# An adaLN block with MoE on one NeuronCore: constant rows by transfer, and flag, v copies and second-batch sums in another order

## Chip, cores and metric

One core of one Trainium2 chip runs the whole program. The metric is the device time of an execution in microseconds; the kernel before was run three times for its median, and one more execution was profiled.

## What is computed

The reference, cut to its steps (b = 2 batches, t = 1024 tokens, e = 128, 16 heads of 8, 8 experts of 512 hidden units with room for 256 tokens each):

```python
sa, ca, ga, sb, cb, gb = (silu(c) @ wmod).reshape(2, 6, 1, 128)    # per batch; ga, gb kept off zero
h = layernorm(x) * (1 + ca) + sa
k, q, v = h @ Wk, h @ Wq, h @ Wv                                   # 16 heads of 8
k, q = layernorm_per_head(k), layernorm_per_head(q)
attn = softmax(causal(q @ k.T / sqrt(8)))
x = x + ga * ((attn @ v) @ Wo + bo)
h = layernorm(x) * (1 + cb) + sb
gate, expert = top1(softmax(h @ router_w))                         # over all 2048 tokens, capacity 256
x = x + gb * gate * (relu(h[expert] @ w1 + b1) @ w2 + b2)
```

## The kernel before

There is no scheduler. The order on each of the five engines is written out by hand, one block per engine, with semaphores between them. Three parts follow one another.

**The lead-in** (the change is all in here). Token statistics of batch 0 (DVE: `tile_stats`, `tile_moments`; ACT: `token_std`, a square root; DVE: reciprocal, L833), normalised tokens `xn`, transposed by PE, scaled into `hT` by ACT (`modulate`), and projected by PE to q and k (`project_qk`, four pieces of 512 columns) and v (`project_v`). Each of the four q/k pieces of a batch then goes through: `square` (ACT), `sums` over each head's 8 values (DVE, L869), `head_std` (ACT, one for two pieces), `rstds` (DVE reciprocal, L876), `scaled` (DVE, L879, into `qkn`). PE turns the pieces (`turn_qk`), ACT applies weight and bias (`affine`, into `qkf`). The eight squares of both batches share two buffers, and the means of the projections are taken out of the weights, so no mean is computed here.

Scores are computed in bf16 with full accuracy: q and k are each split into three bf16 parts (first: DVE cast L903, with the rest by subtraction L904; second: ACT `second`; third: POOL, L566), and DMAs interleave six products of parts into rows n = 0 to 5 of every 8 of `stack[b]` (SP's and POOL's `stack_part`, L397, 128 KB each; SP sends 20 of them for batch 0, POOL 4). Rows 6 and 7 of every 8 are constants: 0 on the q side and 1 on the k side. In the general case rows 6, 7 of q hold a shift, the negated row maximum.

Whether that is needed is decided by a flag: a bound on the scores from the layernorm weights. DVE multiplies the weight rows (`bprod`, L823 to L831), ACT takes a root (L704), DVE ends the bound and compares it (L907 to L916, seven one-element operations, each waiting for the one before). SP, PE and DVE then read the word into a register (`read_flag`, L388) and branch over the block `maxima`, some hundreds of instructions, which these inputs do not need.

The copies of v out of PSUM (`copy_v`, ACT, L673) fill `vz`. PE's `modulation_rows` (L1366) computes the modulation vectors of both batches as rows, into the banks `psV` and `psM`; DVE copies them (L1185). PSUM has eight banks: three pairs `psS`, and `psV`, `psM`. `psN` is the first bank of `psS[2]`, `psO[1]` the second.

**The attention loop.** 144 units of 4 blocks of 128x128 scores: PE `scores(n)` (L1435), ACT exponential (L734), POOL masks the diagonal blocks (L587), PE `values(n)` (L1467). PE runs four units ahead. Beside it run the splitting of batch 1, the projection by Wo, the router, the scatter to experts and the transfers of expert weights. `scores(0)` writes `psS[2]`, `scores(1)` `psS[0]`, `scores(2)` `psS[1]`; the last two wait for `q_n`, the count of `scaled` pieces. `stack_there` makes an engine wait for the transfers into `stack[b]`.

**The experts.** 16 units of two matrix products with relu, scattered into the output.

At the start POOL writes constants: `ident`, `e8`, `zeros`, `onesb`, then the whole of `stack[0]` by two memsets of 128x4096 words (L531, L533), `spare` (one row of zeros and one of ones), parts of `vz`, and later `mask`. `stack[1]` gets its constant rows by four DMAs out of `spare` (L451), issued by SP after its part transfers of batch 0. `xn` of batch 1 is computed by POOL (L552).

Of the kernel before, what the change touches and what calls it, by code (L numbers as in the profile page):

```python
# [27 lines left out]
BF16_ONES = 1.0 + 0x3F80 / 2.0 ** 23  # L28


def adaln_block(nc, x, Wk, Wq, Wv, Wo, bo, kln_w, kln_b, qln_w, qln_b,
# [133 lines left out]
    with ExitStack() as ctx:  # L165
# [242 lines left out]
        def _(sp):  # L408
# [17 lines left out]

            def stack_shift(b):
# [4 lines left out]
            sp.wait_ge(k_st[0], 2)  # L432
# [15 lines left out]
            sp.wait_ge(k_sp, 2)  # L448
            for a in range(2):
                for n in range(TERMS, ROWS):  # L450
                    sp.dma_start(stack[1][n:P:ROWS, a, :, :].rearrange("p h (r t) -> p (h r) t", t=512),  # L451
                                 spare[n:P:ROWS, a:a + 1, :].to_broadcast([P // ROWS, 2 * NP, 512])
                                 ).then_inc(k_st[1], 16)
# [58 lines left out]
        def _(pool):  # L512
            chain = [0]

            def link(ins):
# [43 lines left out]
            link(nc.gpsimd.memset(mask[:, :], 0.0))  # L559
            nc.gpsimd.affine_select(out=mask[:, T - P:T], in_=mask[:, T - P:T], compare_op=ALU.is_ge, fill=NEG,  # L560
                                    base=0, pattern=[[-1, P]], channel_multiplier=1).then_inc(v_set, 1)

# [36 lines left out]
            pool.wait_ge(k_st[0], 2)  # L599
            for half in range(2):  # L600
                third_parts(half)
                for a in range(2):
                    pool.wait_ge(q_3, 2 * half + a + 1)
                    stack_part(pool, 0, half, a, 2, st_g[half])
            for t in range(mask_units(), TT):
# [13 lines left out]
        def _(act):  # L619
# [1030 lines left out]
```

## Time and profile before

| | us |
|---|---|
| median of 3 runs | 246.61 |
| lowest, highest | 245.99, 248.48 |
| the profiled execution, its own time | 247.68 |
| its span, first to last instruction | 245.9 |
| busy: PE, DVE, ACT, POOL | 205.7, 150.0, 176.2, 121.2 |

Times in rows count from the start of the span; 1.7 us of the profiled execution lie outside it. A row of the timeline has start, duration, engine, line, operation, output<-inputs, shapes and count; in brackets stands how long the engine had been idle before and whose result ended that. PEclk is the granted clock of TensorE as a share of its upper level of 2.4 GHz; 0.50 is the lower level, 1.2 GHz.

### The profile page before, as it was taken

To read this page: it belongs to the slowest core of one execution; us is meant where nothing else is said; L and a number is where in the kernel's file an instruction comes from. 1 tells how busy PE (TensorE), PEld (TensorE's weight loads), DVE (VectorE), ACT (ScalarE), POOL (GpSimd) and SP (SyncE) were. 2 spreads that over 40 slices of the span, in tenths; PEclk is the share of its full clock that TensorE was granted. 3 is DMA by queue.
4 is the path that set the end of the run, shared out by engine and by line. 5 is a ranking of instruction groups with operands and counts; after the bars stand their busy time and mean duration, and the time that the engine had idled before them with its cause. 6 is when DMAs were issued, how large, how long until landed. Compare 5 with 4: busy or idle time off the path is not lost.

```text
span 245.9 us, 7303 instructions
## 1 busy us (share of the span) xinstructions
PE 205.7 (84%) x2818; PEld 133.2 (54%) x2818; DVE 150.0 (61%) x531; ACT 176.2 (72%) x247; POOL 121.2 (49%) x199
## 2 busy tenths in 40 slices
PE   7399781489899999999599989999989638999970
PEld 2168660134543534443156567667756527999960
DVE  3998898781768487320013965755472556999860
ACT  2256574499988999999689989899989623444420
POOL 8907556066810515156546653263343210777783
PEclk9958997569999999999979999999999956999996
DMA  5500059983223565001112232233230052253332
GB/s 152 139 1 0 3 152 243 235 153 129 88 91 105 161 180 161 3 4 49 46 56 77 67 111 57 76 111 109 67 113 25 5 144 76 73 74 33 32 35 22
DMA packets 26973, 21.25 MB, mean 86 GB/s; under 512 B 2718, under 2 KB 25263, under 8 KB 26932
## 3 DMA queue, kind: packets, MB, share of 16 engines
q1 hardware_dynamic: 23924, 18.17, 27.0%
q0 software_dynamic: 3008, 2.54, 6.5%
q8 instruction: 26, 0.43, 0.7%
q14 instruction: 15, 0.12, 0.2%
HBM read 8.13 MB, written 5.34 MB: 55 GB/s over the span
## 4 chain that ended last, share of the span: by engine, by line
PE 60%; DVE 21%; ACT 9%; issue 5%; DMA 2%; POOL 1%; POOLq 1%; DVEq 0%; SPq 0%; ACTq 0%
PE psV L1467 22%; PE psS L1435 11%; ACT pbuf L734 8%; PE psS L1560 6%; PE psM L1613 3%; PE psS L1613 3%; PE psM L1501 2%; DVE silu L817 2%; PE psM L1506 2%; PE psS L1310 2%; PE psM L1511 2%; PE psM L1481 2%; DMA xt<-in_L_attn_x 2%; DVE var L869 1%; DVE qkn L879 1%
## 5 line engine op out<-in xcount | busy, mean ns | idle before, releaser
L734 ACT ACTIVATE pbuf<-psS 128x1024 f32<-128x1024 f32 x144 | 135.0, 1060 | 12.4 <-PE psS L1435 11.5
L587 POOL TENSOR_SCALAR_AFFINE_SELECT pbuf<-pbuf 128x256 f32<-128x256 f32 x128 | 53.8, 441 | 79.8 <-ACT pbuf L734 77.2
L1467 PE MATMUL psV<-pbuf,vz 128*18 128x128 f32 (+1 forms) x1760 | 78.5, 312 | 2.8 <-ACT pbuf L734 2.1
L1467 PEld LDWEIGHTS psV<-pbuf,vz 128*18 128x18 f32 x1760 | 45.5, 98 | 27.6 <-issue 16.1
L1435 PE MATMUL psS<-stack 64*128 64x256 bf16 (+3 forms) x480 | 49.9, 306 | 6.0 <-DVE qkn L879 3.0
L1435 PEld LDWEIGHTS psS<-stack 64*128 64x128 bf16 x480 | 17.4, 95 | 33.9 <-ACT pbuf L734 18.1
L611 POOL DMA_INDIRECT out<-sq,back x16 | 24.8, 1550 | 6.3 <-issue 3.8
L754 ACT ACTIVATE qkn<-psS,b1c 128x128 f32<-128x128 f32 x32 | 10.0, 364 | 16.5 <-PE psS L1560 16.4
L1024 DVE COPY ots<-psV 128x512 f32<-128x512 f32 x8 | 5.5, 690 | 24.8 <-PE psV L1467 24.8
L1560 PE MATMUL psS<-xeT,stack 128*128 128x128 f32 x128 | 18.5, 291 | 0.1
L573 POOL DMA_INDIRECT dispatched<-h,slot x14 | 13.8, 989 | 9.3 <-DVE slot L1147 5.7
L1560 PEld LDWEIGHTS psS<-xeT,stack 128*128 128x128 f32 x128 | 16.9, 206 | 0.6 <-DVE xeT L1177 0.6
L1082 DVE COPY attnT<-psM 128x512 f32<-128x512 f32 (+1 forms) x10 | 5.8, 584 | 10.9 <-PE psM L1501 10.9
L1260 DVE TENSOR_SCALAR qkn<-psS,b1c 128x128 f32<-128x128 f32 x32 | 9.7, 342 | 1.0 <-PE psS L1560 0.2
L552 POOL TENSOR_SCALAR xn<-xt,mv,nw 128x128 f32<-128x128 f32 x8 | 6.2, 787 | 7.4 <-DVE nw L803 7.4
L869 DVE TENSOR_REDUCE var<-sq 128x64 f32<-128x512 f32 x8 | 8.3, 1075 | 1.5 <-DVE flag L916 0.9
L1613 PE MATMUL psS<-stack,qkn 128*128 128x128 f32 x64 | 8.5, 276 | 0.8 <-DVE qkn L1260 0.8
L1276 PE MATMUL psS<-warmth 128*128 128x512 bf16 x21 | 7.8, 535 | 1.5 <-DVE warmth L807 1.5
L625 ACT ACTIVATE nw<-mv,epsc 128x8 f32<-128x8 f32 (+1 forms) x3 | 0.9, 299 | 11.3 <-DVE mv L787 11.3
L782 DVE BATCH_NORM_STATS2 bst<-xt 128x6 f32<-128x128 f32 x32 | 6.9, 280 | 3.1 <-DMA xt<-in_L_attn_x 2.9
L1310 PE MATMUL psS<-wqk,hT 128*128 128x256 f32 x32 | 8.6, 422 | 0.2 <-ACT hT L649 0.2
L1613 PE MATMUL psM<-stack,qkn 128*128 128x128 f32 x64 | 8.5, 276 | 0.0
(212 smaller groups left out, 287.2 us busy)
## 6 DMA issues: line engine op xcount, KB each, us to landing
stack<-parts SPq DMA_DIRECT2D x44, 128.0 KB, 2.6
stack<-in_L_ffn_w SPq DMA_DIRECT2D x32, 128.0 KB
dispatched<-zeros SPq DMA_DIRECT2D x8, 132.0 KB, 1.7
dispatched_last<-zeros SPq DMA_DIRECT2D x8, 132.0 KB, 1.9
xe<-dispatched SPq DMA_DIRECT2D x4, 264.0 KB, 4.2
xt<-in_L_attn_x SPq DMA_DIRECT2D x2, 512.0 KB, 4.1
stack<-spare SPq DMA_DIRECT2D x4, 256.0 KB, 6.3
out<-xt SPq DMA_DIRECT2D x3, 256.0 KB, 2.5
```

Of the source, the lines that this page charges most:

```text
L573: nc.gpsimd.indirect_dma_start(out=(xl_dram if stage == STAGES - 1 else xs_dram)[:, :], out_offset=bass.IndirectOffsetOnAxis(ap=slot[:, t: ...
L587: ins = nc.gpsimd.affine_select(out=v, in_=v, compare_op=ALU.is_ge, fill=0.0, base=0, pattern=[[0, 2], [1, P]], channel_multiplier=-1)
L611: nc.gpsimd.indirect_dma_start(out=out_rows, out_offset=bass.IndirectOffsetOnAxis(ap=back[:, half, e:e + 1], axis=0), in_=ye[:, n % NY, :] ...
L734: nc.scalar.activation(pbuf[n % NPB][:, :, :], psS[(n + 2) % NPS][:, :, :], ACT.Exp).then_inc(s_exp, 1)
L754: ins = nc.scalar.activation(hid[:, n % 2, f, :], psS[n % 2][:, 0, P * f:P * f + P], ACT.Relu, bias=b1c[:, f, e:e + 1])
L869: V.tensor_reduce(var[:, n, :].rearrange("p (c h) -> p c h", h=NP), sq[:, n % 2, :].rearrange("p (c s h) -> p c h s", s=HD, h=NP), AX.X, A ...
L1260: ins = V.tensor_scalar(hid[:, n % 2, f, :], psS[n % 2][:, 1, P * (f - 2):P * (f - 1)], b1c[:, f, e:e + 1], 0.0, ALU.add, ALU.max)
L1310: ins = T_.matmul(dst[:, 256 * t:256 * t + 256], hT[:, at:at + P], wqk[:, :, :].rearrange("p a d -> p (a d)"), start=True, stop=True)
L1435: ins = T_.matmul(psS[(n + 2) % NPS][:, g, P * k:P * k + w], stack[b][rows, 1, p, j * P:j * P + P], stack[b][rows, 0, p, i * P:i * P + w], ...
L1467: ins = T_.matmul(psV[r0:r0 + 2 * VW, c[0] * P:(c[0] + len(c)) * P], vz[:, b * NT + j, p // 4, p % 2 * 2 + g, z:z + 2 * VW], src[:, at[0]: ...
L1560: ins = T_.matmul(psS[n % 2][:, f // 2, P * (f % 2):P * (f % 2) + P], w1s[:, e, P * f:P * f + P], xeT[:, n % 2, :], start=True, stop=True)
L1613: ins = T_.matmul((psN, psM)[n % 2][:, 0:D], hid[:, n % 2, f, :], w2s[:, e, D * f:D * f + D], start=(f == 0), stop=(f == FC - 1))
```

## The change

- POOL's two memsets of `stack[0]` go. SP issues `stack_fill(0)`, the four transfers that batch 1 has had (256 KB each), right after its last input. `stack_there` now waits for the fills of either batch.
- The memset and select of `mask` move on POOL behind the third parts of batch 0.
- The last four row products of the flag (`bprod` 4:6, its absolute value and two reductions) move on DVE from ahead of the first reciprocal to behind the second batch's statistics; ACT's root moves ahead of `head_std(0, 0)`.
- The seven flag operations move on DVE from behind the splitting of batch 0 to behind `sums(0, 3)`.
- Batch 1's four sums now run in a row, then reciprocals and scaling. ACT copies v between `square(1, 3)` and both `head_std(1, ...)`; `second(3)` and `square(1, 2)` change places.
- The second half of batch 1's v goes to `psO[1]` and not to `psM`. So `modulation_rows(1)` waits for the fourth `affine`, not for the copies of v, and `scores(0)` for both halves of v.
- PE turns the first q/k of batch 0 between the two halves of batch 1's `xn`.

```diff
@@ stack_there
             engine.wait_ge(st_d[b][half], 16 * STACK_DMAS[b])
+            engine.wait_ge(k_st[b], 16 * 2 * (ROWS - TERMS))
             if b == 0:
                 engine.wait_ge(st_g[half], 16 * ON_POOL)
-            else:
-                engine.wait_ge(k_st[1], 16 * 2 * (ROWS - TERMS))
@@ SP
+            def stack_fill(b):
+                for a in range(2):
+                    for n in range(TERMS, ROWS):
+                        sp.dma_start(stack[b][n:P:ROWS, a, :, :].rearrange("p h (r t) -> p (h r) t", t=512),
+                                     spare[n:P:ROWS, a:a + 1, :].to_broadcast([P // ROWS, 2 * NP, 512])
+                                     ).then_inc(k_st[b], 16)
+
+            sp.wait_ge(k_sp, 2)
+            stack_fill(0)
...
-            sp.wait_ge(k_st[0], 2)
...
+            stack_fill(1)
@@ POOL
-            nc.gpsimd.memset(stack[0][:, 1, :, :].rearrange("p h t -> p (h t)").bitcast(F32),
-                             BF16_ONES).then_inc(k_st[0], 1)
-            nc.gpsimd.memset(stack[0][:, 0, :, :].rearrange("p h t -> p (h t)").bitcast(F32), 0.0).then_inc(k_st[0], 1)
...
-            pool.wait_ge(k_st[0], 2)
@@ ACT
                 square(0, n)
+            act.wait_ge(c_bs, 1)
+            nc.scalar.activation(bsum[:, 4:6], bsum[:, 2:4], ACT.Sqrt).then_inc(c_bq, 1)
             head_std(0, 0)
             square(0, 3)
-            act.wait_ge(c_bs, 1)
-            nc.scalar.activation(bsum[:, 4:6], bsum[:, 2:4], ACT.Sqrt).then_inc(c_bq, 1)
...
             second(2)
+            square(1, 2)
             second(3)
-            square(1, 2)
+            square(1, 3)
+            copy_v(1, (psN, psO[1]))
             head_std(1, 0)
-            square(1, 3)
-            copy_v(1, (psN, psM))
             head_std(1, 1)
@@ DVE
-            normalised(0)
...
+            for n in range(3):
+                sums(0, n)
+            rstds(0, 0)
+            for n in range(2):
+                scaled(n)
+            sums(0, 3)
             dve.wait_ge(c_bs, 1)
...
             V.tensor_scalar(flag[:, :], bsum[:, 6:7], 1.0, None, ALU.add).then_inc(c_fl, 1)
+            rstds(0, 1)
+            for n in range(2, 4):
+                scaled(n)
...
-            normalised(1)
+            for n in range(4):
+                sums(1, n)
+            dve.wait_ge(q_T, 4)
+            for half in range(2):
+                rstds(1, half)
+                for n in range(2 * half, 2 * half + 2):
+                    scaled(n)
@@ PE
+            turn_second(0)
             pe.wait_ge(q_n, 2)
             turn_qk(0)
+            turn_second(1)
...
+            pe.wait_ge(q_f, 3)
             for half in range(2):
-                pe.wait_ge(q_f, 3 + half)
-                project_v((psN, psM)[half], 4 * half).then_inc(v_mm, 1)
+                project_v((psN, psO[1])[half], 4 * half).then_inc(v_mm, 1)
...
                 if b:
-                    pe.wait_ge(v_cp, 4)
+                    pe.wait_ge(q_f, 4)
...
                 if n == 0:
-                    pe.wait_ge(v_cp, 3)
+                    pe.wait_ge(v_cp, 4)
```

What this does to the order of two engines, first on DVE from the second statistics of the lead-in to the first split. Before:

```order
L863 RECIPROCAL nw<-nw 128x8
L803 SCALAR_TENSOR_TENSOR nw<-mv,nw 128x8
L869 TENSOR_REDUCE var<-sq 128x64 x3
L876 RECIPROCAL rstd<-std 128x128
L879 TENSOR_TENSOR qkn<-psS,rstd 128x512 x2
L869 TENSOR_REDUCE var<-sq 128x64
L876 RECIPROCAL rstd<-std 128x128
L879 TENSOR_TENSOR qkn<-psS,rstd 128x512 x2
```

And the same place on DVE in the changed kernel, up to the first of the flag's operations:

```order
L855 RECIPROCAL nw<-nw 128x8
L800 SCALAR_TENSOR_TENSOR nw<-mv,nw 128x8
L857 TENSOR_TENSOR bprod<-bprod 1x16
L858 SCALAR_TENSOR_TENSOR bprod<-bprod 1x8
L860 TENSOR_REDUCE bsum<-bprod 1x1
L861 TENSOR_REDUCE bsum<-bprod 1x3
L866 TENSOR_REDUCE var<-sq 128x64 x3
L873 RECIPROCAL rstd<-std 128x128
L876 TENSOR_TENSOR qkn<-psS,rstd 128x512 x2
L866 TENSOR_REDUCE var<-sq 128x64
L889 SCALAR_TENSOR_TENSOR bsum<-bsum 1x1
```

Four products and, after the fourth sum (L866), the flag (L889 and six more) have come in between; the second reciprocal follows them.

Next on DVE the end of the flag and batch 1's normalisation. Before:

```order
L915 TENSOR_SCALAR bsum<-bsum 1x1
L916 TENSOR_SCALAR flag<-bsum 1x1
L388 TENSOR_LOAD flag
L869 TENSOR_REDUCE var<-sq 128x64 x3
L876 RECIPROCAL rstd<-std 128x128
L879 TENSOR_TENSOR qkn<-psS,rstd 128x512 x2
L869 TENSOR_REDUCE var<-sq 128x64
L876 RECIPROCAL rstd<-std 128x128
L879 TENSOR_TENSOR qkn<-psS,rstd 128x512 x2
```

And the same place on DVE in the changed kernel:

```order
L906 CAST parts<-qkf 128x512
L907 TENSOR_TENSOR pbuf<-qkf,parts 128x512
L387 TENSOR_LOAD flag
L866 TENSOR_REDUCE var<-sq 128x64 x4
L873 RECIPROCAL rstd<-std 128x128
L876 TENSOR_TENSOR qkn<-psS,rstd 128x512 x2
L873 RECIPROCAL rstd<-std 128x128
L876 TENSOR_TENSOR qkn<-psS,rstd 128x512 x2
```

The read of the flag (TENSOR_LOAD) now follows the last split at once, and the fourth sum stands ahead of the first reciprocal.

Last on PE, from batch 1's v to the branch, with the semaphores waited for. Before:

```order
L1317 MATMUL psM<-wv,hT 128x128 [waits q_f]
L1317 MATMUL psM<-wv,hT 128x128 x3
L1366 MATMUL psV<-wm,silub 128x512 [waits c_sb]
L1366 MATMUL psM<-wm,silub 128x512 [waits v_cp,c_sb]
L388 TENSOR_LOAD flag [waits c_fl]
L1536 COMPARE_AND_BRANCH
```

And the same place on PE in the changed kernel:

```order
L1314 MATMUL psS<-wv,hT 128x128 x7
L1367 MATMUL psV<-wm,silub 128x512 [waits c_sb]
L1367 MATMUL psM<-wm,silub 128x512 [waits q_f,c_sb]
L387 TENSOR_LOAD flag [waits c_fl]
L1537 COMPARE_AND_BRANCH
```

The instructions are the same; the second modulation product waits for `q_f`, the affines, where it waited for `v_cp`, the copies of v.

## Rows read from the trace of the kernel before

**Rows 1.** Windows: engines' busy us, granted clock, DMA share, GB/s, in three stretches
```profile
13.00:20.00 7.00, 6.83 (x23) 4.86 (x23) 6.15 (x43) 4.14 (x9) 0.14 (x1) 0.51 0.00 1
...
42.00:48.20 6.20, 3.19 (x8) 0.98 (x9) 5.43 (x8) 1.89 (x3) 0.00 (x0) 0.50 0.96 235
...
54.00:195.00 141.00, 131.96 (x2348) 75.91 (x2342) 69.84 (x266) 130.90 (x144) 62.15 (x132) 0.99 0.28 83
```

**Rows 2.** Timeline, 4.5 to 13.95 us: POOL's constants, DVE and ACT
```profile
6.06 3.50 POOL L533 MEMSET stack<- 128x4096 f32 x1
...
7.08 5.13 DVE L817 TENSOR_SCALAR silu<-silu 128x2 f32<-128x2 f32 x1
...
8.36 0.20 ACT L628 ACTIVATE warm<-epsc 128x1 f32<-128x1 f32 x1
...
11.90 0.28 POOL L540 TENSOR_SCALAR_AFFINE_SELECT upper<-onesb 128x128 bf16<-128x128 bf16 x1
...
13.19 0.30 ACT L625 ACTIVATE nw<-mv,epsc 128x8 f32<-128x8 f32 x1 [4.62 <-DVE mv L787]
...
13.46 0.16 DVE L827 TENSOR_TENSOR bprod<-bprod 1x16 f32<-1x16 f32 x1
...
13.90 0.18 DVE L833 RECIPROCAL nw<-nw 128x8 f32<-128x8 f32 x1
```

**Rows 3.** Timeline, 19 to 30 us: POOL's tokens, DVE around batch 0's normalisation
```profile
19.86 6.25 POOL L552 TENSOR_SCALAR xn<-xt,mv,nw 128x128 f32<-128x128 f32 x8 [7.37 <-DVE nw L803]
20.30 3.11 DVE L869 TENSOR_REDUCE var<-sq 128x64 f32<-128x512 f32 x3 [0.54 <-ACT sq L656]
...
27.48 0.95 DVE L876 RECIPROCAL rstd<-std 128x128 f32<-128x128 f32 x1 [0.88 <-ACT std L664]
...
29.67 0.41 DVE L903 CAST parts<-qkf 128x512 bf16<-128x512 f32 x1
```

**Rows 4.** DVE's timeline, 33 to 38 us, and the group of POOL's L566
```profile
33.92 1.12 DVE L907 SCALAR_TENSOR_TENSOR bsum<-bsum 1x1 f32<-1x1 f32 x1
...
36.54 0.14 DVE L915 TENSOR_SCALAR bsum<-bsum 1x1 f32<-1x1 f32 x1
36.72 0.14 DVE L916 TENSOR_SCALAR flag<-bsum 1x1 int32<-1x1 f32 x1
37.81 1.08 DVE L869 TENSOR_REDUCE var<-sq 128x64 f32<-128x512 f32 x1 [0.94 <-DVE flag L916]
...
L566 POOL TENSOR_TENSOR parts<-res,parts x2: 1149/1380/1612, 33.4 to 35.0; 128x512 bf16<-128x512 f32 x2
```

**Rows 5.** Timeline, 40 to 54 us: v copies, second modulation product, first scores, first exponentials
```profile
40.68 0.67 ACT L673 ACTIVATE vz<-psS 128x256 f32<-128x256 f32 x2
...
42.04 2.04 PE L1366 MATMUL psM<-wm,silub 128*128 128x512 f32 x2 [5.91 <-ACT vz L673]
44.02 0.60 PE L1435 MATMUL psS<-stack 64*128 64x512 bf16 x1
...
45.45 1.29 DVE L879 TENSOR_TENSOR qkn<-psS,rstd 128x512 f32<-128x512 f32 x2
...
47.59 1.46 PE L1435 MATMUL psS<-stack 64*128 64x512 bf16 x7 [2.96 <-DVE qkn L879]
...
48.23 5.66 ACT L734 ACTIVATE pbuf<-psS 128x1024 f32<-128x1024 f32 x6 [2.28 <-PE psS L1435]
```

**Rows 6.** Transfers: landing of `xt` and `spare` (page, medians), SP's last twelve parts, batch 1's fills
```profile
xt<-in_L_attn_x SPq DMA_DIRECT2D x2, 512.0 KB, 4.1
stack<-spare SPq DMA_DIRECT2D x4, 256.0 KB, 6.3
...
L397 SPq DMA_DIRECT2D stack<-parts x12: 597/600/916, 36.1 to 43.7; - x12
...
DMA to landing us min/median/max: 3.1/3.8/4.5
...
46.02 3.74 SPq L451 DMA_DIRECT2D stack<-spare  x4
```

More of the change, by code:

```diff
@@ L27 @@
 SAFE = 64.0
-BF16_ONES = 1.0 + 0x3F80 / 2.0 ** 23
 def adaln_block(nc, x, Wk, Wq, Wv, Wo, bo, kln_w, kln_b, qln_w, qln_b,
@@ L447, in _ @@
                          b2.rearrange("e d -> (e d)").partition_broadcast(P)).then_inc(l_b2, 16)
[L448 to L453, printed above, removed]
+            stack_fill(1)
             for e in range(E):
@@ L558, in _ @@
             ins.then_inc(c_sb, 1)
-            link(nc.gpsimd.memset(mask[:, :], 0.0))
-            nc.gpsimd.affine_select(out=mask[:, T - P:T], in_=mask[:, T - P:T], compare_op=ALU.is_ge, fill=NEG,
-                                    base=0, pattern=[[-1, P]], channel_multiplier=1).then_inc(v_set, 1)
             def third_parts(half):
@@ L604, in _ @@
                     stack_part(pool, 0, half, a, 2, st_g[half])
+            link(nc.gpsimd.memset(mask[:, :], 0.0))
+            nc.gpsimd.affine_select(out=mask[:, T - P:T], in_=mask[:, T - P:T], compare_op=ALU.is_ge, fill=NEG,
+                                    base=0, pattern=[[-1, P]], channel_multiplier=1).then_inc(v_set, 1)
             for t in range(mask_units(), TT):
@@ L864, in _ @@
             offsets()
+            V.tensor_tensor(bprod[:, 4:6, :], bprod[:, 1:3, :], bprod[:, 1:3, :], ALU.mult)
+            link(V.scalar_tensor_tensor(out=bprod[:, 0, :], in0=bprod[:, 0, :], scalar=-1.0,
+                                        in1=bprod[:, 0, :], op0=ALU.mult, op1=ALU.max))
+            V.tensor_reduce(bsum[:, 0:1], bprod[:, 0, :], AX.X, ALU.max)
+            V.tensor_reduce(bsum[:, 1:4], bprod[:, 3:6, :], AX.X, ALU.add).then_inc(c_bs, 1)
             def sums(b, n):
@@ L883, in scaled @@
                         [P, 512 // (HD * NP), HD, NP]), ALU.mult).then_inc(q_n, 1)
-            def normalised(b):
-                for n in range(3):
-                    sums(b, n)
-                rstds(b, 0)
-                if b:
-                    dve.wait_ge(q_T, 4)
-                for n in range(2):
-                    scaled(n)
-                sums(b, 3)
-                rstds(b, 1)
-                for n in range(2, 4):
-                    scaled(n)
-            normalised(0)
-            for n in range(4):
-                half, a = divmod(n, 2)
-                dve.wait_ge(q_f, n + 1)
-                first = parts[:, a, 0, 512 * half:512 * half + 512]
-                link(V.tensor_copy(first, qkf[:, a, :]))
-                V.tensor_tensor(rest[n], qkf[:, a, :], first, ALU.subtract).then_inc(q_r, 1)
+            for n in range(3):
[4 more added lines that the diff above has]
+            sums(0, 3)
             dve.wait_ge(c_bs, 1)
@@ L916, in _ @@
             V.tensor_scalar(flag[:, :], bsum[:, 6:7], 1.0, None, ALU.add).then_inc(c_fl, 1)
+            rstds(0, 1)
+            for n in range(2, 4):
+                scaled(n)
+            for n in range(4):
+                half, a = divmod(n, 2)
+                dve.wait_ge(q_f, n + 1)
+                first = parts[:, a, 0, 512 * half:512 * half + 512]
+                link(V.tensor_copy(first, qkf[:, a, :]))
+                V.tensor_tensor(rest[n], qkf[:, a, :], first, ALU.subtract).then_inc(q_r, 1)
             def split(n):
@@ L1181, in _ @@
             general = read_flag(dve, flag, "general")
-            normalised(1)
+            for n in range(4):
+                sums(1, n)
[4 more added lines that the diff above has]
+                    scaled(n)
             for b in range(B):
@@ L1341, in _, with turn_second @@
             keep_warm(8, psM[:, :])
-            for half in range(2):
+            def turn_second(half):
                 pe.wait_ge(n_p, half + 1)
```

5 lines of the change are left out of this document (removed).

## The prediction

> **What bounds the kernel now.** I read the windows first: which stretches are full, and at which clock. From 54 to 195 us the attention loop keeps PE busy 131.96 of 141.00 us and ACT 130.90 [rows 1]. Nothing in that loop is changed, so a gain or a loss has to come from when it starts, 48.23 us, the first exponential on ACT [rows 5]. The 48 us ahead of it are one chain of small dependent steps. In the timeline the reader is to see three places there where an engine waits and not works. First, a 128x2 TENSOR_SCALAR on DVE (L817) takes 5.13 us; it begins while POOL writes a 128x4096 memset, and ends at 12.21, with POOL's select of `upper`, 11.90 + 0.28 us [rows 2]. Second, between the splitting of batch 0 and the sums of batch 1, DVE computes the one-word flag: from 33.92 to 36.86 us, of which L907, one element, takes 1.12 us beside POOL's L566, and reading the flag back costs 0.94 us more [rows 4]. Third, the first unit of scores has its first matmul at 44.02 us and the next one at 47.59, while ACT sits idle 2.28 us [rows 5]. DVE's last normalisation (L879, 45.45 + 1.29 = 46.74) ends just ahead, but unit 0 needs none of it.
>
> **Step 1, the two memsets go (3.50 us each; the second is shown in rows 2).** POOL then ends its constants at about 12.2 - 7.0 = 5.2 to 5.7 us, before L817 issues at 7.08. What does L817 then cost? Its nearest rows are one-element DVE operations without a neighbour on POOL, 0.14 us (L916) [rows 4]; I take 0.16, and its successors start 4.97 earlier. What is late next is ACT: its square-root table and warm-up end at 8.56 [rows 2], so the token deviations, 0.30 us, end at 8.88, and the reciprocal L833 starts at 8.90 in place of 13.90: 5.0 us earlier. Four of the eight row-product operations leave this place; they stood between the deviations' end (13.49) and 13.90, so without them nothing more is gained than is counted here. The inputs should be in: the second half of x is issued ahead of the fills and lands 4.1 us after its issue [rows 6], and DVE does 2.8 us of other work between the reciprocal and it. PE loses an idle stretch too; its clock was 0.51, the lower level, from 13 to 20 us after it had idled [rows 1], and now it should stay at the upper. The chain runs through DVE's statistics there, so I count that at nothing.
>
> The Trainium skill (SBUF — State Buffer, "SBUF: two separate sides") says that VectorE and GpSimd take a shared port pair as an exclusive lock, whoever is first holding it for the whole instruction. By that L817 would go on when the memset running at 7.08 ends, at 9.56, and last 2.5 us; the trace says 5.13, through six POOL instructions in a row. The gain of this step would be 2.5 by the page and is 5.0 by the row; the measurement decides.
>
> **Step 2, the four transfers.** SP issues four 256 KB fills after its last input, from 8.3 us, and no engine needs them before the scores. Batch 1's own four land in 6.3 us at the median [rows 6], under other traffic, so these are in by 20 us, while the part transfers follow the first split, after 26 (step 4). They cost nothing. Above: 2.2 us, the 6.3 of a fill less the 4.1 of x, if the second half of x were held as long as a fill.
>
> **Step 3, four row products after the second statistics.** They stood from 13.46 to 13.90, 0.44 us [rows 2]. They now come where DVE idles 0.54 us for ACT's square, from 19.76 to 20.30 [rows 3]. In the new schedule that is 14.7, and the products end at 15.15; ACT's deviation ends at 14.3 and its square, no longer held by a slow PE, 0.6 later, at 14.9. So they show 0.2 us, and the sums start at 15.15 against 20.30: 5.15 earlier. The bound above is the lock: POOL starts eight operations (L552, 6.25 us, 0.78 each) at 19.86, 0.1 us after DVE is free. If a two-input product comes too late it waits one of them (0.8) or all (6.25). The products are the next thing DVE issues, ahead of POOL by a hair, so I take nothing.
>
> **Step 4, the flag between the sums and the second deviations of batch 0.** Seven linked operations of 0.14, issued 0.18 apart (36.54 to 36.72), are 1.26 us [rows 4]. The idle there is 0.88 [rows 3]. Net 0.38: batch 0's splitting (L903, 29.67) starts 4.8 earlier, at 24.9. Below: 0, if ACT is late anyway; above: 0.8 for each of two operations that meet POOL, as L907 meets L566 now [rows 4].
>
> **Step 5, the flag leaves its old place.** From 33.92 to 37.81 are 3.89 us; the read, 0.94, stays [rows 4]. So 2.95 is gained, and the sums of batch 1 start 7.75 earlier, at 30.06.
>
> **Step 6, the other order of batch 1.** Now: 37.81 to 46.74 is 8.93 us. After: four sums at 1.0 each (3.11 for three, rows 3), to 34.1; ACT squares the fourth until 33.0, copies v until 34.3 (twice 0.67, rows 5) and its deviation ends at 34.7, so DVE waits 0.6; then twice a reciprocal of 0.95 [rows 3] and two products, 1.29 [rows 5], 4.5 us, to 39.2. That is 0.1 to 0.2 worse than now: 7.55 earlier at the end of normalisation.
>
> **Step 7, v and the modulation rows in other banks.** Now PE's second modulation product waits for the copies of v (5.91 us idle, 42.04), and after it come flag, branch and unit 0 at 44.02 [rows 5]. In the new order it only waits for the fourth affine, so it runs right behind v at 31.1, and the branch is passed by 33.1. Unit 0 then wants the v copies (34.3) and the first half's parts. Of these SP issues ten; the last of them is the second of the twelve of rows 6, 36.1 + 0.6, and lands 3.8 later, 40.6; 4.8 earlier that is 35.8.
> What follows is the piece no row settles: the 3.57 us between the two matmuls of unit 0. No semaphore stands between them; PE had jumped over a large untaken block, at a DMA share of 0.96 [rows 1], so I take it to be waiting for its code. If that wait starts with the branch, it is over by 36.7, and the third exponential is limited by the last normalisation: 39.2 + 0.7 = 39.9 against 48.23 + 2 x 0.94 = 50.1, a gain of 10.2. If it starts at the first matmul, 35.8, it ends at 39.4, and the third exponential starts at 41.9: 8.2. I take 9.4, between them, nearer the first since a jump comes once.
> The Trainium skill (Runtime: NRT & Kernel Launch, "Instruction fetch mechanics") says a taken branch whose target is outside the window held forces a fetch by DMA before execution goes on. That would put the start at the branch, and give the 10.2.
>
> **Sum.** The loop starts 9.4 us earlier, and nothing in it or behind it changes. The profiled execution took 247.68 with a span of 245.9; it would take 238.3, the median of the runs, 246.61, becomes 237.2. A measurement here tells about 1% from nothing, 2.5 us.
>
> **Rivals.**
> (a) *The lock at the moved products.* POOL's eight operations hold it without a gap, as the memsets did: DVE stands until 14.86 + 6.25 = 21.1, and 6.0 of the 9.4 are gone: 243.2. For: L817 outlasted six instructions. Against: L907 ended at the border of two POOL operations (L566, 1.61 long from 33.41) [rows 4], and the order of issue.
> (b) *The code comes later.* The branch now falls into the middle of the part transfers. If the fetch waits until their last has landed (43.7 + 4.5 = 48.2 now [rows 6], 44 then), the first exponential is at 44.6: a gain of 3.6, 243.0. Against: now it came through while transfers were queued.
> (c) *Slower.* The same mechanism taken further: the fetch comes through only when SP's whole queue is empty, thus behind batch 1's four fills too: the last is issued at 46.02 + 3.74 - 0.9 and lands 6.3 later, 55.2 now [rows 6] and 51.1 then. First exponential 51.8, 3.6 later than now: 250.2. It turns into a loss from a fetch later than 47.6. Against: at 47.59 the matmul ran with the fills still in flight [rows 5, 6].
> (d) *The clock.* PE works near its limit in the loop (0.94 busy). One more stretch at the lower level as long as the 7 us of rows 1 costs at most 7 x 0.5 x 0.94 = 3.3: 240.5. No reason for one, but the stretch at 0.50 around the loop's start [rows 1] may move into fuller work.
> (e) *No effect*: some transfer, not the chain, sets the loop's start: 246.6. The landing of the parts is the candidate, but it is itself 4.8 earlier.
>
> **Chances.** Forecast 0.66, range of its own 235.8 to 239; (a) 0.07; (b) 0.11; (c) 0.03; (d) 0.10; (e) 0.03. Range: below, the 10.2 of step 7 and 1 us for a PE that keeps its clock, and the lowest run, 235.0; above I cut in (b) and (a), at 241.5, leaving about 0.2 out. Faster by over 1%: 0.94; within: 0.03; slower: 0.03.
>
> **What would show it.** In the new trace: the silu TENSOR_SCALAR at 7.1 with 0.2 us; the reciprocal behind it at 8.9; the products of 0.15 each near 14.7, not one of 6; the flag's seven operations near 21.5; the first cast at 24.9; sums of batch 1 from 30.1, four in a row; the last L879 row ending near 39.2; the first exponential between 37.3 and 40, the third near 41; from there to the end 195.9 us as now (50.1 to 245.9). A first exponential after 42 says (b); a stretch of over 197.5 behind the third says (d).

## The result and the profile after

The changed kernel took 235.82 us (median of 4, 235.57 to 236.43) beside 247.13 (245.99 to 248.48) for the kernel before on the same chip: ratio 0.9544, 95% interval 0.9489 to 0.9599. Its profiled execution took 235.88 with a span of 234.1, against 247.68 and 245.9. The forecast was 237.2, from a gain of 9.4; the gain was 11.3 by the medians and 11.8 by the profiled executions.

First the place of L817 [rows 2], now L814, in the timeline of the changed kernel (two rows of PE are with it):

```profile
6.08 0.23 PE L1279 MATMUL psM<-ident,crow 2*128 2x2 f32 x1 [0.53 <-DMA b1r<-in_L_ffn_b]
...
6.71 3.59 PE L1273 MATMUL psS<-warmth 128*128 128x512 bf16 x8
...
7.32 0.17 DVE L814 TENSOR_SCALAR silu<-silu 128x2 f32<-128x2 f32 x1
...
9.10 0.20 DVE L825 RECIPROCAL nw<-nw 128x8 f32<-128x8 f32 x1 [0.39 <-ACT nw L622]
...
11.04 0.16 DVE L833 COPY modc<-psM 128x2 f32<-128x2 f32 x1 [0.51 <-PE psM L1291]
```

The 5.13 us are 0.17, and the reciprocal starts at 9.10 instead of 13.90. The last row is new: DVE now waits for PE. The eight matmuls of the second row are fillers, whose results nobody reads. Next the moved products and the flag, in DVE's timeline:

```profile
15.50 0.16 DVE L857 TENSOR_TENSOR bprod<-bprod 1x16 f32<-1x16 f32 x1
...
15.93 3.06 DVE L866 TENSOR_REDUCE var<-sq 128x64 f32<-128x512 f32 x3
...
22.10 0.18 DVE L889 SCALAR_TENSOR_TENSOR bsum<-bsum 1x1 f32<-1x1 f32 x1
...
23.21 0.14 DVE L898 TENSOR_SCALAR flag<-bsum 1x1 int32<-1x1 f32 x1
23.28 0.93 DVE L873 RECIPROCAL rstd<-std 128x128 f32<-128x128 f32 x1
24.25 1.29 DVE L876 TENSOR_TENSOR qkn<-psS,rstd 128x512 f32<-128x512 f32 x2
25.45 0.42 DVE L906 CAST parts<-qkf 128x512 bf16<-128x512 f32 x1
...
29.10 0.69 DVE L907 TENSOR_TENSOR pbuf<-qkf,parts 128x512 f32<-128x512 f32 x1
30.09 1.10 DVE L866 TENSOR_REDUCE var<-sq 128x64 f32<-128x512 f32 x1 [0.30 <-ACT sq L653]
```

These answer to [rows 3, 4]. In the kernel before, the flag's first operation (L907 there, at 33.92) took 1.12 us; the same operation, now L889, takes 0.18, long before POOL's third parts begin (29.14). From the end of the last residual (29.79) to the sums of batch 1 lie 0.30 us, and nothing shows of the flag's read. Last the start of the loop, PE, DVE and ACT, beside [rows 5]:

```profile
31.76 1.02 PE L1367 MATMUL psM<-wm,silub 128*128 128x512 f32 x2
...
36.59 0.61 PE L1436 MATMUL psS<-stack 64*128 64x512 bf16 x6 [3.80 <-DMA stack<-parts]
37.02 1.94 ACT L731 ACTIVATE pbuf<-psS 128x1024 f32<-128x1024 f32 x2 [0.89 <-PE psS L1436]
37.56 1.29 DVE L876 TENSOR_TENSOR qkn<-psS,rstd 128x512 f32<-128x512 f32 x2
...
38.91 1.46 PE L1436 MATMUL psS<-stack 64*128 64x512 bf16 x10 [1.71 <-DVE qkn L876]
39.56 1.94 ACT L731 ACTIVATE pbuf<-psS 128x1024 f32<-128x1024 f32 x2 [0.60 <-PE psS L1436]
```

The reader is to see that unit 0 is no longer torn into two pieces 3.57 us apart, that it now waits for the parts, and unit 2 for the last normalisation (it ends at 38.85). The first three exponentials start at 37.02, 37.94 and 39.56; before at 48.23, 49.15 and 50.05. The third is 10.5 us earlier. The remaining 1.3 of the 11.8 lie behind it: 195.9 us from there to the end of the span before, 194.6 after. In the windows, before and then after:

```profile
117.00:122.20 5.20, 2.44 (x40) 0.94 (x34) 0.00 (x0) 3.75 (x5) 3.48 (x9) 1.00 0.20 54
122.20:125.70 3.50, 3.50 (x40) 1.62 (x36) 0.69 (x1) 2.32 (x3) 0.89 (x3) 0.51 0.15 42
```
```profile
105.00:110.00 5.00, 3.67 (x49) 1.08 (x41) 0.00 (x0) 4.69 (x6) 3.74 (x9) 1.00 0.29 84
110.00:115.00 5.00, 3.85 (x73) 2.29 (x73) 0.69 (x1) 3.74 (x5) 2.11 (x6) 1.00 0.14 38
```

The kernel before has a stretch of 3.5 us inside the loop at 0.51, the lower level (1.2 GHz), in which PE is busy throughout and does 40 matmuls; in the 5.2 us ahead of it PE had been busy 2.44 us. After, the same place of the program stays at the upper level.

### The profile page after: what moved, and what is told of

Its sections match the earlier page's. It is cut to its first block, busy times and chain, and to the rows that moved or that the text cites. A ratio compares the mean times of both kernels' runs of the same rounds, so it can differ in the third digit from the quotient of the medians.

```text
span 234.1 us, 7306 instructions
## 1 busy us (share of the span) xinstructions
PE 201.7 (86%) x2817; PEld 131.9 (56%) x2818; DVE 143.9 (61%) x531; ACT 175.4 (75%) x247; POOL 114.8 (49%) x197
## 3 DMA queue, kind: packets, MB, share of 16 engines
q1 hardware_dynamic: 25012, 19.22, 30.4%
## 4 chain that ended last, share of the span: by engine, by line
PE 60%; DVE 20%; ACT 8%; issue 6%; DMA 1%; POOL 1%; SPq 1%; POOLq 1%; ACTq 0%; DVEq 0%
PE psV L1468 23%; PE psS L1436 12%; PE psS L1561 7%; ACT pbuf L731 6%; PE psS L1614 3%; PE psM L1614 3%; PE psM L1502 2%; DVE var L866 2%; DVE qkn L876 2%; PE psM L1507 2%; PE psM L1512 2%; PE psM L1482 2%; DVE rstd L873 2%; PE psS L1273 2%; DMA b1r<-in_L_ffn_b 1%
## 5 line engine op out<-in xcount | busy, mean ns | idle before, releaser
L1436 PE MATMUL psS<-stack 64*128 64x256 bf16 (+3 forms) x480 | 48.3, 301 | 7.4 <-DMA stack<-parts 3.8
L1561 PE MATMUL psS<-xeT,stack 128*128 128x128 f32 x128 | 19.0, 296 | 0.1
L1273 PE MATMUL psS<-warmth 128*128 128x512 bf16 x21 | 8.7, 583 | 1.5 <-DVE warmth L804 1.5
L1614 PE MATMUL psS<-stack,qkn 128*128 128x128 f32 x64 | 9.2, 290 | 0.3 <-issue 0.3
L1614 PEld LDWEIGHTS psS<-stack,qkn 128*128 128x128 f32 x64 | 8.4, 206 | 0.6 <-ACT qkn L751 0.6
L866 DVE TENSOR_REDUCE var<-sq 128x64 f32<-128x512 f32 x8 | 8.2, 1080 | 0.3 <-ACT sq L653 0.3
L1307 PE MATMUL psS<-wqk,hT 128*128 128x256 f32 x32 | 7.5, 382 | 0.6 <-ACT hT L646 0.6
```

Source lines behind the costliest of these rows:

```text
L866: V.tensor_reduce(var[:, n, :].rearrange("p (c h) -> p c h", h=NP), sq[:, n % 2, :].rearrange("p (c s h) -> p c h s", s=HD, h=NP), AX.X, A ...
L1273: T_.matmul(dst, warmth[:, 0:P], warmth[:, :], start=True, stop=True)
L1436: ins = T_.matmul(psS[(n + 2) % NPS][:, g, P * k:P * k + w], stack[b][rows, 1, p, j * P:j * P + P], stack[b][rows, 0, p, i * P:i * P + w], ...
L1561: ins = T_.matmul(psS[n % 2][:, f // 2, P * (f % 2):P * (f % 2) + P], w1s[:, e, P * f:P * f + P], xeT[:, n % 2, :], start=True, stop=True)
L1614: ins = T_.matmul((psN, psM)[n % 2][:, 0:D], hid[:, n % 2, f, :], w2s[:, e, D * f:D * f + D], start=(f == 0), stop=(f == FC - 1))
```

## The experiments

There are twelve runs. Each is the changed kernel with one edit, where nothing else is said; each time stands beside the kernel before on the same chip: 249.25 us for runs 1, 3, 4 and 6, 247.43 for runs 2, 7, 8 and 9, 247.42 for runs 5, 10, 11 and 12. Medians from different chips are therefore compared by their ratios to it.

**1. The memsets back.** POOL writes `stack[0]` again by two memsets, and SP issues no fills for batch 0.

```diff
-            stack_fill(0)
...
+            nc.gpsimd.memset(stack[0][:, 1, :, :].rearrange("p h t -> p (h t)").bitcast(F32),
+                             BF16_ONES).then_inc(k_st[0], 1)
+            nc.gpsimd.memset(stack[0][:, 0, :, :].rearrange("p h t -> p (h t)").bitcast(F32), 0.0).then_inc(k_st[0], 1)
```

> The changed kernel with step 1 alone undone: POOL's two memsets are back, the first four fills are gone. Chain theory (DVE is held at the silu operation while POOL writes): that operation goes from 0.17 to about 5 us, the second statistics from 12.5 to 16.7, the first exponential from 37.0 to 41.2, the time to about 240.0 (4.2 slower). Rival (the memsets were hidden and the gain came from the other edits): the time stays within 1 us of 235.8, the first exponential within 1 us of 37.0.

241.96 us (241.10 to 242.60), ratio 0.971 (0.9635 to 0.9785). DVE's timeline:

```profile
7.13 5.08 DVE L820 TENSOR_SCALAR silu<-silu 128x2 f32<-128x2 f32 x1
...
13.59 0.20 DVE L831 RECIPROCAL nw<-nw 128x8 f32<-128x8 f32 x1 [0.17 <-ACT nw L628]
```

The stall is back with the memsets, 5.08 us to the end at 12.21, and the third exponential is at 43.85, 4.3 later than in the changed kernel. The expected 4.2 us in the time agree by the ratios (0.971 less 0.9544, 4.1 us).

**2. The fills alone.** Here the base is the kernel before: its two memsets become the four transfers, all else stays.

> The kernel before with the four fills in place of the two memsets and nothing else. Chain theory: the silu operation falls to 0.17 us, everything to the flag moves 4.2 to 5.0 earlier. But PE then passes its branch earlier too and the code wait follows it as before, so the first exponential moves from 48.2 by 4 to 5, to about 43.7; time 4 to 5 less than before, about 0.98 of it. Rival (the fills in the queue or the order of the flag eat it): less than 2 us.

242.69 us (242.52 to 243.05), ratio 0.9816 (0.9750 to 0.9881): 4.7 of the 11.3 us. The silu operation takes 0.17 and the sums start at 14.91, 5.4 earlier. Runs 1 and 2 meet: 4.7 alone, and the other edits without it 7.2 (249.25 x 0.029), sum 11.9. PE at the loop's start, in the timeline:

```profile
36.28 2.05 PE L1366 MATMUL psM<-wm,silub 128*128 128x512 f32 x2 [6.00 <-ACT vz L673]
42.85 1.46 PE L1435 MATMUL psS<-stack 64*128 64x512 bf16 x8 [4.52 <-issue]
```

Ahead of PE's branch, which it passed at 37.86, lay all that unit 0 needs: the parts of the first half had landed at 34.5, and the third copy of v ended at 35.86. PE waits 4.52 us with no semaphore behind it ("issue"), and unit 0 starts 5.0 us behind the branch. The first exponential follows at 43.50 (43.7 expected).

**3. The flag back in its old place.** The block of seven operations moves behind the splitting again.

```diff
             sums(0, 3)
-            dve.wait_ge(c_bs, 1)
...
-            V.tensor_scalar(flag[:, :], bsum[:, 6:7], 1.0, None, ALU.add).then_inc(c_fl, 1)
             rstds(0, 1)
...
                 V.tensor_tensor(rest[n], qkf[:, a, :], first, ALU.subtract).then_inc(q_r, 1)
+            dve.wait_ge(c_bs, 1)
...
+            V.tensor_scalar(flag[:, :], bsum[:, 6:7], 1.0, None, ALU.add).then_inc(c_fl, 1)
```

> The changed kernel with the seven flag operations back behind the splitting of batch 0 (the four products and the root stay where the change put them). Chain theory: from the last residual to the sums of batch 1 the 0.30 us become 3.9 as before, 0.2 come back ahead of it, so the last normalisation ends 3.4 later, near 42.2, the third exponential moves by 3.0 to 3.4, the time to about 239. Rival (the landing of the parts at 36.3 sets the loop's start): the first exponential stays at 37.0 and the time moves by less than 1 us.

238.66 us (236.96 to 239.63), ratio 0.9602 (0.9525 to 0.9678). Its timeline on DVE:

```profile
20.20 1.09 DVE L866 TENSOR_REDUCE var<-sq 128x64 f32<-128x512 f32 x1
21.76 0.95 DVE L873 RECIPROCAL rstd<-std 128x128 f32<-128x128 f32 x1 [0.47 <-ACT std L661]
...
28.20 1.11 DVE L898 SCALAR_TENSOR_TENSOR bsum<-bsum 1x1 f32<-1x1 f32 x1
...
29.52 0.91 DVE L901 SCALAR_TENSOR_TENSOR bsum<-bsum 1x1 f32<-1x1 f32 x1
...
32.03 1.07 DVE L866 TENSOR_REDUCE var<-sq 128x64 f32<-128x512 f32 x1 [0.89 <-DVE flag L907]
```

From the last residual (28.28) to the sums are 3.75 us, against 0.30 in the changed kernel: 3.45 gained, the read's 0.89 included. Where that went is told by the row of the flag's read (duration in ns, then first and last start), here and then in the changed kernel:

```profile
L387 DVEq TENSOR_LOAD <-flag x1: 736/736/736, 31.2 to 31.2; - x1
```
```profile
L387 DVEq TENSOR_LOAD <-flag x1: 544/544/544, 29.1 to 29.1; - x1
```

In the old place the read starts when the flag is written (31.14) and DVE stands. In the changed kernel it runs from 29.11 to 29.66, under the last residual (29.10 to 29.79). In the new place the flag costs 0.62: from the fourth sum's end to the reciprocal 1.09 (22.19 to 23.28) instead of 0.47. The last normalisation ends at 40.74 and the third exponential starts at 41.45, 1.9 us later than in the changed kernel; 3.4 and 3.0 to 3.4 were expected. This trace was 0.88 us ahead when its sums started (15.05 for 15.93), so the flag's place is worth 2.8 us here, which is 3.45 less 0.62. In the time of the whole kernel the two ratios differ by 0.006, less than their intervals.

**4. v in the old bank.** The second half of v goes to `psM` again, and `modulation_rows(1)` waits for the copies of v.

```diff
-                project_v((psN, psO[1])[half], 4 * half).then_inc(v_mm, 1)
+                pe.wait_ge(q_f, 3 + half)
+                project_v((psN, psM)[half], 4 * half).then_inc(v_mm, 1)
...
-                    pe.wait_ge(q_f, 4)
+                    pe.wait_ge(v_cp, 4)
```

> The changed kernel with the second half of batch 1's v back in psM, so that the second modulation product waits for the copies of v. Code theory (PE waits for its instructions from the branch on, about 4 us): the product starts at 34.1, the branch is passed near 36.2, the second matmul of unit 0 comes at 39 to 40 and the first exponential near 40, the third near 42; time about 238. Rival (the 3.57 us before were something else, or the code is there at once): the first exponential at 37.0 to 37.8, time within 0.8 of 235.8.

238.45 us (238.12 to 239.31), ratio 0.9584 (0.9509 to 0.9660). PE and ACT in its timeline:

```profile
33.30 1.89 PE L1367 MATMUL psM<-wm,silub 128*128 128x512 f32 x2 [2.24 <-ACT vz L670]
...
39.80 1.46 PE L1436 MATMUL psS<-stack 64*128 64x512 bf16 x8 [4.60 <-issue]
...
40.45 1.02 ACT L731 ACTIVATE pbuf<-psS 128x1024 f32<-128x1024 f32 x1 [5.21 <-PE psS L1436]
```

The modulation product waits for ACT, the branch is passed at 35.01 and not at 30.52, and unit 0 starts 4.8 us behind it, 3.5 after its parts have landed (36.3). The normalisation had ended at 37.99.

**5. The same without the jump.** Kernel 4, and on PE the block for the general case ahead of the loop is left out, so that PE has nothing to jump over there. The kernel leaves out the row maxima of batch 0 on PE.

```diff
-            with pe.If(general != 0):
-                maxima(0)
```

> The run with the second half of v back in its old bank, and in it PE's block for the general case taken out, so that PE has nothing to jump over; it leaves out the computation of the row maxima on PE, which these inputs do not need. With the block the first score matmul ran at 39.80, 4.8 us behind the branch and 3.5 behind the landing of the parts. If that was PE waiting for its code after the jump, the first score matmul now runs with the landing of the parts or the modulation products, at 36.4 to 36.9, unit 0's exponential at 37.2 (40.45 with the block), and the time is up to 3 us under 238.5, if the normalisation, which ended at 37.96, sets no later start: 236 to 237. If something else held it (a transfer, a wait the rows do not show), it stays at 39.8 and the time at 238.5.

```profile
33.91 2.04 PE L1367 MATMUL psM<-wm,silub 128*128 128x512 f32 x2 [2.24 <-ACT vz L670]
36.83 1.03 PE L1436 MATMUL psS<-stack 64*128 64x512 bf16 x6 [0.88 <-DMA stack<-parts]
...
109.89 1.04 PE L1436 MATMUL psS<-stack 64*128 64x512 bf16 x6 [2.78 <-issue]
```

In this timeline unit 0 starts with the landing of its parts (36.7), 2.97 us earlier than in kernel 4, although all in front of it ran 0.6 later; "issue" is gone. So what held PE in kernel 4 was the jump and the code behind it. The exponentials start at 37.48 and 39.30 (first, third), against 40.45 and 42.27. As a time the run gives less: 237.31 us (234.42 to 239.07), for 236 to 237 expected, ratio 0.9556 (0.9487 to 0.9626), inside kernel 4's interval. The third row has a part in that: the second jump, over the maxima of batch 1, stands in the loop; PE waits 2.78 us there, again with no semaphore behind it, and the clock then reads 0.50 from 108.9 to 115.7.

**6. The old order of batch 1's sums.**

```diff
-            for n in range(4):
+            for n in range(3):
                 sums(1, n)
+            rstds(1, 0)
...
+            sums(1, 3)
+            rstds(1, 1)
```

> The changed kernel with batch 1's sums, deviations and second parts in the old order. Working of step 6: the last normalisation ends within 0.3 us of now (38.85), the time is the same within 0.5. Rival (four sums in a row is what lets unit 1 start early, or late): the sixth piece is normalised at 36.3 as against 36.7 and the first exponentials move, the time moves by 0.5 to 1 either way.

236.92 us (235.69 to 238.00), ratio 0.9526 (0.9442 to 0.9610): no difference from the changed kernel (0.9544). The normalisation ends at 39.06 instead of 38.85, and unit 0 starts at 37.37 with the parts, so PE waits no longer for it. ACT does: its second deviation and the load of the exponential's table come later (the table is in at 38.05), and the first exponential starts at 38.17, 0.80 behind unit 0 and not 0.65 as in run 7.

**7. The changed kernel again.**

> The changed kernel itself, for a direct comparison with the three beside it on one chip. Expected: 0.95 to 0.96 of the kernel before. Its trace also tells what varies between two profiled executions of one program: where PE's clock first rises (10.3 us in the first one) and whether the loop has a stretch at the lower level.

236.07 us (234.96 to 237.41), ratio 0.9561 (0.9479 to 0.9643). Sums at 15.53, unit 0 at 37.25 (`[4.92 <-DMA stack<-parts]` in its row), third exponential at 39.73. Its start answers a question that the changed kernel's trace left:

```profile
5.64 0.23 PE L1279 MATMUL psM<-ident,crow 2*128 2x2 f32 x1
...
6.28 3.59 PE L1273 MATMUL psS<-warmth 128*128 128x512 bf16 x8
```

The program is the same, PE had no pause of 0.53 us (0.09 here), and the eight matmuls are as slow. From one execution to the next the start of unit 0 moves by 0.7 us and the third exponential by 0.2. Between 44.1 and 187 us no stretch reads 0.50.

**8. and 9. Fillers for PE.** Two more keep-warm matmuls ahead of the first products, and ten ahead of the first scores, into a bank that these scores write afterwards.

```diff
-            keep_warm(9, psS[0][:, 0, :])
+            keep_warm(11, psS[0][:, 0, :])
```
```diff
                     pe.wait_ge(v_cp, 4)
+                    keep_warm(10, psS[2][:, 0, :])
```

> The changed kernel with 11 and not 9 matmuls that keep PE busy at the start. Theory: in the changed kernel PE paused 0.53 us before its first transposes, the clock rose only at 10.3 us, eight more such matmuls took 3.59 us in place of 1.90, and the modulation product came 0.5 to 0.9 us late on DVE's chain. With no pause the clock rises near 6, DVE's first sum of squares starts near 15.1 and not 15.9, and the time is 0.5 to 0.9 less. Rival (the clock's rise is not tied to that pause): same time, or 0.4 more where the two matmuls hold up the transposes.

> The changed kernel with ten idle matmuls behind the copies of v, ahead of unit 0 of the scores. Theory: PE, idle from 32.8 to 36.6, fell to the lower clock at 37.6 for 6.8 us, and the loop's first units ran 0.8 us slower than ACT's pace for it; with the matmuls in between the clock stays and the tenth exponential comes 0.5 to 0.8 us earlier, if the ten, 2.3 us, end before the parts land at 36.3. Rival (they cannot start before PE's code has come, near 35.7): unit 0 is late by up to 2.3 us and the time 1 to 2 us more.

The early one: 235.87 us (234.15 to 236.07), ratio 0.9522 (0.9445 to 0.9599). Its PE timeline answers the 3.59 us of the result:

```profile
4.92 1.49 PE L1273 MATMUL psS<-warmth 128*128 128x512 bf16 x3
...
6.83 1.90 PE L1273 MATMUL psS<-warmth 128*128 128x512 bf16 x8
8.56 0.50 PE L1290 MATMUL psM<-sT,wm 128*128 128x2 f32 x4
```

Eight matmuls of 512 columns in 1.90 us are the upper level, in 3.59 us the lower. That is read from the durations: the window of the changed kernel from 6.3 to 8.2 us shows a clock of 1.00 although the matmuls in it take 0.45 us each, for its record of the clock begins only at 10.28. The modulation products end at 9.4 instead of 11.0, the sums start at 15.44 instead of 15.93, and the gain ends there: the parts land at 38.05, unit 0 starts at 38.14.

Whether the two fillers did this is not shown. Both traces with them (runs 8 and 10) are fast here. But the other twelve all have nine matmuls ahead of the first products, and in five of them (the kernel before, runs 2, 3, 4 and 12) the eight took 1.90 us too, in seven 3.46 to 3.59. PE's pause does not sort them: 0.13 to 0.78 us in the fast ones, 0.09 to 0.61 in the slow ones. Run 3, with the longest pause of all:

```profile
5.80 0.19 PE L1279 MATMUL psM<-ident,crow 2*128 2x2 f32 x1 [0.78 <-DMA b1r<-in_L_ffn_b]
...
6.20 1.90 PE L1273 MATMUL psS<-warmth 128*128 128x512 bf16 x8
```

The late one: 234.72 us (234.49 to 235.38), ratio 0.9492 (0.9429 to 0.9555). The windows of 37.6 to 44.4 us, the changed kernel and then this one:

```profile
37.60:44.40 6.80, 5.23 (x44) 1.92 (x48) 4.60 (x14) 5.91 (x7) 3.92 (x10) 0.50 0.87 212
```
```profile
37.60:44.40 6.80, 5.16 (x58) 2.19 (x58) 4.84 (x15) 6.36 (x8) 3.98 (x11) 0.75 0.74 196
```

In the changed kernel PE works at 0.50 here, after 3.80 us of idling; with the filler at 0.75 on the mean, 58 matmuls instead of 44, and the tenth exponential starts at 46.16 instead of 46.76. Most of that is there at the third already (39.10 for 39.56), and 0.24 of it comes from a normalisation that ended earlier (38.61), which the filler has no part in.

**10. Both fillers.**

> The changed kernel with both fillers that were tried singly: two more keep-warm matmuls at PE's start (235.87 alone) and ten ahead of the first score unit (234.72 alone). If the clock in 37 to 44 us is what the second returned, and the first returned 0.5 us ahead of it that then went to the landing of the parts, both together give 234.2 to 234.8, ratio to the kernel before 0.948 to 0.952. If 234.72 was chance, it is back at 235.9, 0.954 to 0.956.

235.91 us (234.01 to 236.68, six executions), ratio 0.9524 (0.9474 to 0.9574). The lower level is held from 41.0 to 44.4 only, but the parts land at 37.9, and the time is that of the changed kernel. No version that beats it is shown; 234.72 alone was within the scatter.

**11. and 12. What holds DVE?** POOL gets a row of operations back to back, begun beside the silu operation: six memsets of 128x512 words, or eight TENSOR_SCALAR of 128x128 that read the tokens.

```diff
+            pool.wait_ge(c_cp, 1)
+            for tile in (h2[:, :, 0:D], attn[:, :, :], attnT[:, :].rearrange("p (t d) -> p t d", d=D)):
+                for half in range(2):
+                    nc.gpsimd.memset(tile[:, 4 * half:4 * half + 4, :], 0.0)
```
```diff
+            pool.wait_ge(c_cp, 1)
+            pool.wait_ge(l_x[0], 16)
+            for i in range(8):
+                nc.gpsimd.tensor_scalar(h2[:, i, 0:D], xt[:, i, :], 1.0, 2.0, ALU.subtract, ALU.mult)
```

> The changed kernel with six memsets of 128x512 words added on POOL, back to back, begun when DVE has made its copy of c, so that they run beside DVE's 128x2 TENSOR_SCALAR (silu, 0.17 us in the changed kernel at 7.3) and the two operations behind it. Nothing reads what they write before it is written anew. If a memset keeps DVE out until the last of POOL's operations in a row has ended, the first DVE operation that meets them lasts some 3 us and ends with the sixth memset, and the normalised tokens start 2 to 3 us late. If it keeps DVE out for the one memset that runs, DVE's operations of that place last at most 0.6 to 0.7 us each. If memsets alone do not keep DVE out, the DVE rows read 0.17 as before; then the 5.1 us of L817 came from POOL's other operations.

> The changed kernel with eight TENSOR_SCALAR operations of 128x128 added on POOL at the same place, which read the tokens and write a buffer that is written anew later; L549's eight of that kind take 0.78 us each. If POOL's operations in a row keep DVE out as one, a DVE operation here lasts up to 6 us. If each keeps it out by itself, DVE's rows here read 0.8 us at most, several of them. If reading operations do not keep DVE's small fp32 operations out, they read 0.17.

The two timelines:

```profile
6.82 1.01 POOL L548 MEMSET h<- 128x512 f32 x2 [1.23 <-DVE cT L814]
...
7.03 0.34 DVE L818 TENSOR_SCALAR silu<-silu 128x2 f32<-128x2 f32 x1
...
7.40 0.17 DVE L819 RECIPROCAL silu<-silu 128x2 f32<-128x2 f32 x1
```
```profile
6.89 5.10 POOL L548 TENSOR_SCALAR h<-xt 128x128 f32<-128x128 f32 x8 [1.29 <-DVE cT L814]
...
7.06 0.17 DVE L818 TENSOR_SCALAR silu<-silu 128x2 f32<-128x2 f32 x1
```

Beside the memsets (0.5 us each) silu takes 0.34 and ends at 7.37, when the first memset ends; the five behind it do not hold it. Beside the reading operations it takes 0.17, as alone. In neither did a row of operations act as one. One two-input product beside them took 0.31 us, its neighbours 0.15. One execution each: 235.54 and 237.60 us, beside 247.42.

## Why the prediction was right, and where its terms were off

**Step 1.** The operation was forecast at 0.16 us and took 0.17; the reciprocal came at 9.10 for 8.90. Taken together 4.8 earlier, not 5.0. One term was wrong: PE's clock was counted at nothing. From 13 to 20 us it is at the upper level, as forecast (1.00 for 0.51), but in this trace the eight matmuls ahead of the modulation product ran at the lower one, 0.45 us each, and DVE waited 0.51 us for that product: the second statistics started 4.17 earlier (16.67 before, 12.50). What lowers it there stays open: with the same matmuls on PE, runs 3 and 4 had the upper level and their sums at 15.05 and 15.09, and the changed kernel once more (run 7) the lower; PE's pause does not decide it (run 8). Nor did it set the loop's start: run 12 had its sums at 15.14 and unit 0 at 37.04, after the 36.59 of the changed kernel. That the 5 us come from the memsets is shown by runs 1 and 2 from both sides.

**What held L817.** The Trainium skill (SBUF — State Buffer, "SBUF: two separate sides") has a lock held for one instruction, between a GpSimd operation and a VectorE operation in a two-port mode (or with two SBUF inputs, where the GpSimd operation reads SBUF). Run 11 agrees with it: silu ended with the memset that ran, 0.17 later than alone. The 5.13 us [rows 2] and run 1's 5.08, which outlasted that memset by 2.6, do not, and run 12, where it did not wait at all beside an operation that reads and writes SBUF, does not follow it either, if the rule covers this operation. Shown is only that the two large memsets bring the stall and that a row of small operations doesn't. Why it lasted until `upper` was written stays open.

**Step 2.** The fills were issued at 8.37 and landed from 12.6 to 17.0, forecast "by 20". The second half of x landed at 10.3 (10.9 before): no cost, and none was found in runs 1 and 2.

**Step 3.** No lock: 0.16 us each, the sums at 15.93 for 15.15. The 0.8 comes from step 1 (second statistics at 12.50 for 11.67) and not from these products. Rival (a), 6 us at this place, is out.

**Step 4.** 0.62 against 0.38, by run 3; the splitting started at 25.45 for 24.9, so 4.2 earlier. **Step 5** was too careful: the read, 0.94, was said to stay and is gone, so the gain there is 3.5 and not 2.95, and the sums of batch 1 start at 30.09, forecast 30.06. Two terms cancelled here, -0.6 and +0.6: a right number at this point says nothing of either. The read's own row shows why (run 3): once the flag is there, the read runs while DVE still works on the last residual.

**Step 6.** 38.85 for 39.2; run 6 says that this order is worth 0.2 us at that place and nothing that the time shows.

**Step 7** held in its mechanism, and the term was undersized: 10.2 (fetch begins at the branch) or 8.2 (at the first matmul), 9.4 taken between, 10.5 measured. Runs 4 and 5 decide it. The wait lies behind the branch: unit 0 starts 4.8 us behind it in run 4 and 5.0 in run 2, and in the kernel before its second matmul 4.05 (43.54 to 47.59); without the jump it is gone. The rule of the Trainium skill (Runtime: NRT & Kernel Launch, "Instruction fetch mechanics") would have given 10.2, and the trace agrees that the wait is counted from the branch. PE need not stand at once, though: the kernel before ran one matmul of unit 0 at 44.02 first. Two more things came together: PE's branch was passed at 30.52 and not 33.1, since it does not wait for the matmuls ahead of it (the modulation product ran from 31.76), so that the code, 4.05 to 5.0 us behind the branch in the traces above, was due at 34.6 to 35.5, ahead of the parts; and PE then stands idle 3.80 us until these are there. The parts' landing, 36.3 for 35.8, is the new bound of the first exponential, the last normalisation that of the third. That holds for this trace: in runs 7 and 12 (unit 0 at 37.25 and 37.04, normalisation done at 38.39 and 37.98) the exponentials run through from the first, and the third comes at 39.73 and 39.51 all the same. Rivals (b) and (c) are out: the fetch did not wait for the queued transfers.

**Rival (d), the clock**, asked for one more stretch at the lower level in the changed kernel; in the profiled executions it was the kernel before that had one more, inside the loop, and it took 1.3 us longer from the third exponential on. The stretch at 0.50 around the loop's start, which (d) also named, lies over the first units in both (from 40.3 to 54.0 us before, from 37.6 to 44.4 now), and there the changed kernel is the slower one: 7.20 us from the third exponential to the tenth, for 6.84 before. The stretch inside the loop is not a property of the change. In all 14 traces (the two kernels and the twelve runs) PE pauses once for 1.0 to 2.8 us, between 107 and 122 us, around its second jump; in all but run 5 the pause ends 3.0 to 3.9 us behind that branch. In five of them the clock then falls: before, runs 1, 2, 5 and 12; in these the stretch from the third exponential to the end takes 195.9 to 198.0 us, in the nine others 193.5 to 194.7. A pause of 2.07 brought the fall in the kernel before, and one of 2.38 in run 10 did not. Three of the five (runs 1, 5 and 12) are variants of the changed kernel. So up to 1.3 of the 11.8 us is an event that falls in some executions, and whether the change makes it rarer is not shown. Rival (e) is out with the result.

**The sum.** Steps 1 to 7 gained 10.5 and not 9.4; the loop and the rest, counted at nothing, 1.3 in the profiled execution. Of the gain 4.7 is the memsets' (run 2). The edits behind them bring 6.6 together (242.69 to 236.07, runs 2 and 7 on one chip). How these divide is shown by the timelines and not by the times: the old place of the flag puts the third exponential 1.9 us later and the old bank of v 2.7 (41.45 and 42.27 for 39.56), in traces that were 0.9 and 0.8 ahead at the sums, while by the ratios the two cost 1.4 and 1.0 us, inside the intervals.

## What to carry to other kernels

When the trace shows an engine waiting with no semaphore behind it, look for the last jump of its program: here the next work came 4 to 5 us behind the first jump, with the transfers running, and 3 to 4 us behind the second; moving the first branch ahead of a wait that is there anyway made it free. A large memset of constants on one engine can hold another's smallest operation, and a transfer out of one row does the same work unseen while nobody waits for the queue. In a chain of handoffs, two wrong terms can meet in a right time; check the forecast at each step and not at the end.

## What was not expected of the hardware

A 128x2 operation on DVE stood 5.1 us beside 128x4096 memsets on POOL and the operations queued behind them, 0.17 more beside a 128x512 one, and not at all beside eight TENSOR_SCALAR. Two one-element operations of the flag (L898 and L901 in run 3) took 1.1 and 0.9 us beside POOL's two-input operations, and each ended when one of those did (29.3 and 30.4); the same two took 0.18 and 0.15 in the changed kernel. The eight fillers behind PE's first products ran at 0.24 us each in seven traces and at 0.43 to 0.45 in the other seven, whatever pause came before; behind the pause at the second jump the clock fell in five traces and not in nine. PE's first branch took 0.35 us in the changed kernel and 3.6 and 3.5 in runs 8 and 10, the two with more fillers at the start, where the wait for the parts hid it; the second took 3.65 in run 5 and at most 1.6 elsewhere. Why is not known.
